# A Mamba stage and the expert stage behind it: preparing block 0 alone, the other blocks' preparation as pieces inside the last stage

**Profiler page.** How to read it: one execution, slowest core, us unless ns; L and a number is a source line. 1 busy time by engine, 2 the same in 40 slices (tenths; PEclk the granted TensorE clock), 3 DMA queues, 4 the chain that set the end, 5 groups by cost and what they waited for, 6 DMA issues and landing times. The chain is left out here.

```text
span 1767.4 us, 33624 instructions
## 1 busy us (share of the span) xinstructions
PE 1357.9 (77%) x12612; PEld 770.4 (44%) x12612; DVE 1268.6 (72%) x2316; ACT 1043.7 (59%) x1868; POOL 764.0 (43%) x808
## 2 busy tenths in 40 slices
PE   6999348978679887887846947344788799699898
PEld 4544124656544355555523322011345445355566
DVE  3598899951368776777658549999999899984200
ACT  1576346533444377788644346533897798885554
POOL 2255000000232434434404016666788688876443
PEclk9999668989779989789968968556999899999999
DMA  6397200000145567777412368997665565460000
GB/s 253 138 359 288 90 0 0 1 0 0 67 150 170 170 129 130 129 146 128 74 35 90 95 162 203 252 222 186 162 148 120 120 155 136 115 146 10 1 13 13
DMA packets 152517, 212.37 MB, mean 120 GB/s; under 512 B 107200, under 2 KB 112256, under 8 KB 139297
## 3 DMA queue, kind: packets, MB, share of 16 engines
q1 hardware_dynamic: 152356, 210.23, 46.3%
HBM read 155.37 MB, written 31.75 MB: 106 GB/s over the span
## 5 line engine op out<-in xcount | busy, mean ns | idle before, releaser
L2819 POOL TENSOR_TENSOR mf_st<-mf_st,mf_c_rep 128x1024 f32<-128x1024 f32 x128 | 301.2, 2353 | 200.7 <-DVE mf_st L2887 200.5
L2887 DVE TENSOR_TENSOR_SCAN mf_st<-mf_dA,mf_u_ps 128x512 f32<-128x512 f32 x256 | 310.2, 1212 | 0.0
L2710 PE MATMUL mf_y_ps<-mf_st,c_consts 128*32 128x512 f32 x512 | 129.8, 719 | 131.0 <-POOL mf_st L2819 95.6
L2998 ACT ACTIVATE mf_dA<-c_dt,c_neg_a 128x496 f32<-128x496 f32 x256 | 163.8, 699 | 67.7 <-DVE mf_st L2887 67.2
L2881 DVE TENSOR_TENSOR mf_u_ps<-mf_st,mf_b_ps 128x512 f32<-128x512 f32 x256 | 177.7, 694 | 20.8 <-DMA mf_st<-xs 9.5
L2842 POOL TENSOR_TENSOR mf_hid<-mf_g,mf_hid 128x512 f16<-128x512 f32 x128 | 149.0, 1165 | 97.1 <-ACT mf_g L3015 96.9
L3012 ACT ACTIVATE mf_hid<-mf_eh,c_vecs 128x512 f16<-128x512 f32 x128 | 88.0, 687 | 123.6 <-PE mf_eh L2761 123.2
L2761 PE MATMUL mf_eh<-mf_parts,mf_w 128*128 128x512 f16 x480 | 122.8, 394 | 22.4 <-POOL mf_parts L2838 20.5
L259 POOL TENSOR_TENSOR c_parts<-mg_ln_hT,c_parts 128x512 f16<-128x512 f32 x8 | 9.1, 1156 | 296.8 <-ACT c_parts L250 296.8
L2123 DVE TENSOR_REDUCE t_mx<-t_s_ps 128x2 f32<-128x514 f32 x128 | 88.0, 688 | 51.9 <-PE t_s_ps L2009 51.7
L2781 PE MATMUL mf_ey<-mf_w,mf_hid 128*128 128x256 f16 x960 | 120.3, 276 | 0.0
(11 more groups left out here) (519 smaller groups left out, 3004.5 us busy)
## 6 DMA issues: line engine op xcount, KB each, us to landing
mf_st<-xs SPq DMA_DIRECT2D x64, 1024.0 KB, 7.2
a_ctx_t<-in_ctx_t SPq DMA_DIRECT2D x16, 1024.0 KB, 9.1
a_ctx_n<-in_ctx_n SPq DMA_DIRECT2D x16, 1024.0 KB, 8.0
cqs<-a_whole_rows SPq DMA_DIRECT2D x16, 512.0 KB, 7.0
mo_raw<-in_l_w SPq DMA_DIRECT2D x16, 512.0 KB, 4.1
ws<-mo_split SPq DMA_DIRECT2D x32, 256.0 KB, 2.6
c_cq<-cqs SPq DMA_DIRECT2D x16, 512.0 KB, 5.1
mf_w<-ws SPq DMA_DIRECT2D x20, 256.0 KB, 10.8
```

What stands on the lines that cost most here:

```text
L2710: m = e.matmul(y_ps[T * j:T * j + T, :], c.pick[:, gg, :], st[u % RING][:, j, :], start=(gg == 0), stop=(gg == 3))
L2819: e.tensor_tensor(half(u, h), half(u, h), over(c_rep[u // UNITS % 2][:, :], [P, 2, BT], 1), ALU.mult).then_inc(hcs("done"), 1)
L2887: e.tensor_tensor_scan(st[u % RING][:, j, :], dA[:, n % AHEAD, :], u_ps[j % 2][:, :], 0.0, ALU.mult, ALU.add).then_inc(hs("done"), 1)
L2998: e.activation(by_batch(dA[:, n % AHEAD, :])[:, :, 1:], dt, ACT.Exp, scale=c.neg_a[:, at:at + 1]).then_inc(dAs("done"), 1)
```

**Timings so far.**

| | us |
|---|---|
| median of 3 runs | 1777.63 |
| the profiled execution | 1769.4 |
| its span, first to last instruction | 1767.4 |
| VectorE busy in the span | 1268.6 (72%) |
| TensorE busy | 1357.9 (77%) |
| ScalarE busy | 1043.7 (59%) |
| GpSimd busy | 764.0 (43%) |
| mean granted TensorE clock | 0.868 |

**Computes.**

```python
xz = xn @ in_proj_w.T + in_proj_b;  x_main, z = split(xz, 2)
xc = silu(conv1d(x_main, conv_w) + conv_b)            # 4 taps along time
ssm = xc @ x_proj_w.T + x_proj_b
B_param, C_param, delta = ssm[:, :16], ssm[:, 16:32], softplus(ssm[:, -1:])
h = exp(A * dt) * h + dt * B_t * x_t                  # scan over 32 time steps, 512 channels x 16 states
y = einsum(h, C_t) + D * x_t;  y = y * silu(z)
...
h = gelu(einsum('nd,edh->neh', xf, w1) + b1);  out = (einsum(h, w2) + b2) * norm_g, summed over 8 experts
```

**Change tried.**

- `l1_inner` normalises and prepares block 0 alone: statistics of 4 tiles first, then the other 12; the normalised rows of all tiles are kept, turned at the end of the stage and copied to `hT` by VectorE. Three buffers `acc`, one for each convolution of VectorE. GpSimd clears `xm` and the spent semaphores. SyncE fetches the first four state inputs and the rows B and C inside this stage. No gates are made in it.
- `l1_blocks` gets a list `HEAD`: for slots 0 to 23 the pieces of each slot. `z` is a gate (2 matmuls), `x` a projection (2), `c` a convolution, now all four on TensorE (4), `r` the rows (4), `s` the step's logits, `d` the spread of the step sizes. Digits: block and channel group. TensorE makes a piece in one of four half banks (two from slot 16 on) after the sums of the slot; ScalarE empties it after the decays; SyncE writes the result to HBM one slot later, behind the slot's state fetch.
- softplus of the step sizes for blocks 1 to 3 goes to GpSimd in small steps over three slots, with exp and log on ScalarE and one reciprocal on VectorE. GpSimd's additions of `out_b` and `m_beta` go to slots 0 to 3 and 4, 6, 11, 15.
- Expert weights: first half in slots 14 to 21, second half in slots 24 to 31. The gate for a skip step is fetched in slot 4n+3 instead of 4n, for use in slot 4n+5.
- `moments` is replaced by `gather` (`bn_stats`, then `bn_aggr`). ScalarE copies the logits from PSUM at p = 7; `gate_squares`, `gate_less`, `gate_norm` move by three slots (p = 10, 12, 14); `gate_norm` has three small steps instead of five.

```diff
 def l1_inner(nc, c):
+            e.wait_ge(silus, DC)
+            for j in range(4):
+                e.dma_start(c.d["xs"][0, :, :, j, :].rearrange("q r t -> r q t"), c.xc[T * j:T * j + T, :, :]).then_inc(x_out, 16)
+            e.wait_ge(x_out, 4 * 16)
+            fetch_states(e, c, 0)
+            e.wait_ge(rows_kept, 1)
+            e.dma_start(c.d["ssm"][:, 0:BT], c.ssm[0:2 * NS, :]).then_inc(ssm_out, 16)
+            e.wait_ge(ssm_out, 16)
+            replicate_rows(e, c, 0)
+            for u in range(1, RING):
+                fetch_states(e, c, u)
...
+            first, others = list(range(KT_)), list(range(KT_, TILES))
+            statistics(first)
+            normalised(first, 1)
+            statistics(others)
+            taps_of(ON_V)
+            for q in range(ON_V):
+                convolve(q)
+            normalised(others, 2)
...
+HEAD = [["z00", "z01"], ["z02", "z03"], ["x10", "x11", "x12"], ["x13", "c10"], ["c11", "z10"], ["c12", "z11"], ["c13", "z12"],
+        ["r10", "z13", "s10"], ["x20", "x21", "x22"], ["x23", "c20"], ["c21", "z20"], ["c22", "d10", "z21"], ["c23", "z22"],
+        ["r20", "z23", "s20"], ["x30", "x31", "x32"], ["x33", "c30"], ["c31", "z30"], ["c32", "d20", "z31"], ["c33"],
+        ["r30", "z32", "s30"], ["z33"], [], [], ["d30"]]
...
+def gather(e, own, variance, m, src):
+    for k in range(KT_):
+        e.bn_stats(m.stats[:, k, :], src[:, k, :]).then_inc(*own())
+    e.wait_ge(*own.now())
+    for k in range(KT_):
+        e.bn_aggr(m.both[:, k, :], m.stats[:, k, :]).then_inc(variance("done"), 1)
...
 SyncE, each slot
-                for n in gates_of(s - 1):
-                    keep_gate(n)
-                if 8 <= s < 8 + 2 * E:
-                    fetch_weight(s - 8)
-                if s < N and s % 4 == 0:
-                    fetch_gate(s // 4)
                 if RING <= s + RING - 1 < N and s > 0:
                     fetch(s + RING - 1)
+                for n in head_of(s - 1) if s else ():
+                    keep_head(n)
+                if 1 <= s <= BLOCKS:
+                    keep_rows(s - 1)
+                if s < N and s % 4 == 3:
+                    fetch_gate(s // 4)
+                if 14 <= s < 14 + E:
+                    fetch_weight(s - 14)
+                if 24 <= s < 24 + E:
+                    fetch_weight(s - 24 + E)
...
 TensorE, each slot
-                for n in gates_of(s):
-                    gate(n)
                 if 1 <= s <= N:
                     sums(s - 1)
+                for n in head_of(s):
+                    head(n)
...
 ScalarE, each slot
                 if s + 1 < N:
                     decays(s + 1)
-                for n in gates_of(s):
-                    silu(n)
-                if p == TURN + 5:
+                for n in head_of(s):
+                    keep_head(n)
+                if soft_of(s, 1):
+                    soft_exp(soft_of(s, 1))
+                if soft_of(s, 2):
+                    soft_log(soft_of(s, 2))
+                if p == TURN + 8:
...
+                if kind == "z":
+                    u, turn = z_index(n) % 2, z_index(n) // 2
+                    if turn:
+                        e.wait_ge(z_out[u], turn * 16)
+                    o = e.activation(c.sz[u], src, ACT.Silu, bias=c.vec["in_b"][:, DC + q:DC + q + 1])
...
 GpSimd, each slot
                 if s < N:
                     weigh(s, 0)
+                if soft_of(s, 1):
+                    soft_minus(soft_of(s, 1))
+                if soft_of(s, 2):
+                    soft_plus_one(soft_of(s, 2))
+                if soft_of(s, 3):
+                    soft_step(soft_of(s, 3))
+                if s < BLOCKS:
+                    residual(s)
+                if s in (4, 6, 11, 15):
+                    shift((4, 6, 11, 15).index(s))
```

More of the change, by code:

```diff
@@ L2286, in l1_inner @@
[L2286 to L2290 removed]
+        lx = Moments(sb, "lx", TILES)
@@ new lines, in convolve @@
+            def convolve(q):
+                e.wait_ge(xs, q + 1)
+                a = by_batch(acc[q][:, :])
+                for k in range(TAPS):
+                    x = c.xm[:, q, :, k:k + T]
+                    w = taps[:, q * TAPS + k:q * TAPS + k + 1]
+                    if k == 0:
+                        e.tensor_scalar(a, x, w, None, ALU.mult).then_inc(*own())
+                    else:
+                        e.wait_ge(*own.now())
+                        o = e.scalar_tensor_tensor(a, x, w, a, ALU.mult, ALU.add)
+                        o.then_inc(*(own() if k < TAPS - 1 else (conv, 1)))
```

676 lines of the change are left out of this document (371 added, 305 removed).

**Predicted.** VectorE was taken to set the pace from slot 24 to 63, a latency chain to bound the inner stage. -73.5 + 3 - 14 - 1 = -85.5 gave 1683.9 us, plus 8.2 to the median: 1692, range 1664 to 1730.

**Outcome.** Change in run time: -3.7%.

The changed kernel takes **1711.4 us** (median of 4 runs, 1711.0 to 1719.9) against 1779.6 for the kernel before beside it: ratio 0.9629, interval 0.9591 to 0.9668. The prediction was 1692, range 1664 to 1730.

A forecast was written before the change was run, and what follows sets the result against it.

The forecast's parts named there:

- Inner stage: Stage preparing block 0 alone: first scan at about 43.5 us instead of 117.0, -73.5 us, bounds -81 and -62.
- low-clock rival: TensorE stays at 1.2 GHz in the inner stage and piece slots: 1790 us, slower than before; chance 0.05.
- Slots 0 to 23: Other blocks' pieces hidden under VectorE's work in these scan slots: together +3 us, bounds -3 and +15.
- The gate's buffer: Slot 1's third gate waits for the first gate's write to land, decays queue behind, VectorE waits: +5 us.
- The reserve of 3.7 us: Slots 0 to 23: loop from scan through pieces to first decay takes 11.3 us, VectorE needs it after 15.0.
- The rival of the eaten reserve: Late gate writes or TensorE's clock exceed 3.7 us of slack, 2 us in each of 18 slots: 1728 us; chance 0.15.
- dear switches: Each switch of ScalarE's function costs 2.56 us, twice its row, +1.5 in 18 slots: 1719 us; chance 0.02.
- Slots 24 to 63: Later gate steps and fewer small VectorE steps: -19 us, counted three quarters, -14; bounds -6 and -20.
- The half on `bn_aggr`: Slots 24 to 63: `bn_aggr` at 0.2 us replaces five small steps behind each set of statistics, gaining 10 us.
- The half on the gate steps: Slots 24 to 63: ScalarE copies logits, VectorE comes three slots later, so its 8.9 us of waits all go.
- The tail: After the last scan, TensorE-bound and untouched but for the same small steps: -1 us, bounds -3 and +2.
- three periods only: Inner stage saves only three blocks' periods, first scan 64.6 us after the start: 1713 us; chance 0.10.

The follow-up runs named there:

- e6: Changed kernel with ScalarE emptying block 0's turned rows ahead of the other 12 tiles' square root: 1706.2 us, ratio 0.9581 to the kernel before.
- e11: e6 plus three extra products on idle TensorE ahead of the first transposes: 1711.3 us, ratio 0.9597 to the kernel before.
- e5: Changed kernel with SyncE writing rows B and C ahead of the first state fetch, states 1 to 3 fetched at the last stage's start: 1703.7 us, ratio 0.9607.
- e12: e10 with SyncE's order as in e5, e11's extra products, block 3's last gates and the later weight loads moved: 1686.1 us, ratio 0.9469.
- e3: Changed kernel with the list of pieces reordered so that gates sharing a buffer are not within two slots: 1711.8 us, ratio 0.9623.
- e7: Changed kernel with gate inputs fetched in slot 4n instead of 4n+3, the first still in slot 3: 1707.7 us, ratio 0.9606.
- e10: Changed kernel with the edits of e3, e6 and e7, rows B and C returned before state fetches, block 0's output projection ahead of slot 18's piece: 1698.3 us, ratio 0.9517.
- e9: Changed kernel with every convolution piece of the last stage computed twice on TensorE, same output: 1737.7 us, ratio 0.9746.
- e4: Kernel before with only the later gate steps, ScalarE's copy of the logits, shorter `gate_norm` and `bn_aggr` in the last stage: 1769.4 us, ratio 0.9939.

**Why the prediction was right, and where it was off.**

The sign, the likeliest case and the range held; the median lies 19.4 us above the forecast, near the end of the forecast's own range (1715). All four parts came out on the slow side, by 5.1, 1.8, 9.8 and 3.8 us, so no part was balanced by another. (The bounds of the parts add up to 1671 and 1727, not to the 1672 and 1715 that the prediction gives.) By the terms of its sum:

1. **Inner stage: -73.5 forecast, -68.4 measured.** The chain, in us behind the stage's first DMA, forecast and measured: projection 8.5 and 11.1, `xs` written 21.0 and 28.0, landed 28.5 and 34.0, rows landed 36 and 41.1, first scan 43.5 and 48.7. So the part with the transfers, whose small write does queue behind the megabyte, was costed well; all that was lost lies ahead of the `xs` writes. The start was scaled with the number of tiles and missed that ScalarE's second square root stands in program order ahead of the rows it must empty (2.6 us; e6 gives 3.1 back). The projection was costed at block 3's passes, 7.03 us, and ran at a granted clock of 0.50 at first (9.79; e11 gives 3.7 back): the low-clock rival came true in this one place and not in the slots. The last 1.7 us are the convolution, not followed further. e5 shows that the forecast's lower bound, the small write ahead of the states, was there to be had, for 4.6 us more. 48.7 - 3.1 - 3.7 - 4.6 = 37.3, and e12, with all three, measured 37.1.
2. **Slots 0 to 23: +3 forecast, +4.8 measured.** The gate's buffer, put at +5, cost 2.6 (e3). The state fetch's wait of 3.0 us is gone as said. The late fetch of the gates, put at +1 together with the added writes, cost 3.4 (e7). Not seen: block 0's output projection stands behind a piece in slot 18, 2.9 us (1.2 in other profiles of the same code), and a square root in slot 20 is awaited for 1.2; with the projection ahead that wait is gone in e10, though the square root is then awaited for 3.4 us (1.7 in e12). So the near match of this part is in part luck: the buffer came out 2.4 us under its term and the fetch 2.4 over, the two unseen waits add 4.1, and VectorE's work fell by 2.3. The pieces are hidden as said: no scan waits for decays outside slot 3. The reserve of 3.7 us itself was not tested. e9 breaks the other condition, that the sums fit into a slot: 9.8 us of TensorE in slots of 7.5 run over whatever the reserve. The rival of the eaten reserve did not occur, nor did dear switches: the load above takes 1.28 us and ScalarE's next function starts 0.02 us behind it. By the Trainium skill ("ScalarE: Activation LUTs", section "What ACT_TABLE_LOAD costs") a drain of about 1380 ns would come on top; neither load shown shows one.
3. **Slots 24 to 63: -14 forecast, -4.2 measured. This is the step that failed.** The half on `bn_aggr` held: it costs 0.10 us (16 in 1.6, forecast 0.2), and the statistics' small steps and their replacement differ by 10.6 us in the stretch's groups (forecast 10; its rows began at the first scan, and 2.7 of their 14.9 us lie in slots 0 to 23, so the match is in part luck). The half on the gate steps did not. The forecast said that the 8.9 us go and that what is late next, the skip steps' sums, is not touched, and took off a quarter for that. But in slots 41 and 57 TensorE is late for the waiting step and for what comes behind it: VectorE waits 12.2 us for it there before and 12.9 after. And the forecast put ScalarE's copy of the logits at nothing for VectorE, although its own rows 8 show small steps with both inputs in SBUF as dear beside GpSimd. Sum of the changes in the groups: logits -8.9, last addition +5.5, skip steps +2.6, a gate's fetch +2.5, the addition into the residual +0.4 (1.3 to 1.7), gate chain +4.1 (15.9 to 20.0: the first addition, whose input now comes from SBUF, +3.9; two further steps, which meet GpSimd at another time, +3.2; the shorter last part, of which one block's falls behind the stretch, -2.9), statistics -10.6: -4.4 against -4.2 measured.
4. **The tail: -1 forecast, +2.8 measured.** It is TensorE's in both, and its clock makes the difference. The 30 us that begin 50 us behind the last scan, in the kernel before and in the changed one:

```profile
1661.60:1691.60 30.00, 24.86 (x152) 15.54 (x153) 3.17 (x12) 13.67 (x21) 10.31 (x10) 0.94 0.06 19
1600.60:1630.60 30.00, 24.94 (x133) 14.90 (x134) 2.13 (x7) 9.70 (x17) 8.98 (x9) 0.83 0.06 19
```

In both TensorE waits 3.5 us for GpSimd some 57 us behind the last scan, and the granted clock falls to 0.50; in the changed kernel it stays there longer and falls again at 73 us. TensorE is as busy but gets through fewer passes. It is not the change's: of the eleven profiles whose tail has part 3 (e4 among them), six take 158.6 or 158.7 us at 0.83, as here, and five 155.5 to 156.5. Why the clock falls a second time in some is open.
5. **From profile to median: +8.2, right.** The profile of before lay under its median, and its stages ahead were 6 us or more earlier than in all others; the changed kernel's profile lies at its own median.

The rival "three periods only" (first scan at 64.6 us) is refuted by 48.7; "slower" would have needed 11.1 us per heavy slot, and these take 7.5 to 8.6, but for the waits named.

**What to carry to other kernels.**

When a wait goes away, ask which engine was late, not which instruction waited: if that engine is still late, the next instruction that needs it will wait, and only work taken off that engine, or off a chain ahead of it, is a gain. When a long chain is cut to its first part, read each queue's program order again: small steps for the other parts, a square root or three fetches, now stand in the middle of it. A copy that spares one engine a wait can make its next step dearer, as the gate's first addition shows. Work hidden under a full engine is hidden slot by slot here: what does not fit into one slot is paid in part, however light its neighbours are.
